# Records composed in place in a ring of three, with a group's indirect DMAs set apart

## The edit

`rec` and `pos` become rings of three, and the addition of the residual and the second normalisation write straight into the record; `x2`, `h2m` and the copies by DMA fall away, and the wait for a free record moves to VectorE's residual. The four indirect DMAs of a group are issued one at a time between GpSimd's other operations. The loops over the groups of GpSimd, TensorE and VectorE are written out (ScalarE's stays a loop). `signs` and `mags`, used only in the preparation, now lie in the ring.

```diff
--- before.py
+++ after.py
@@ -47,6 +47,7 @@
     REGION = T + P
     DUMMY = E * REGION
     SLOTS = NT + E - 1
+    RECS = 3
     RING = 6
     WHOLE = SLOTS // RING * RING
     HEAD = RING - 1
@@ -128,12 +127,10 @@
         o_sb = sb("o_sb", [P, TG * NC, 2, HD])
         oT = sb("oT", [P, TG, P])
         xb = sb("xb", [P, TG, D])
-        x2 = sb("x2", [P, TG, D])
         ln2_st = sb("ln2_st", [P, TG, 6])
         ln2_mv = sb("ln2_mv", [P, TG, 2])
         ln2_rs = sb("ln2_rs", [P, TG])
         h2 = sb("h2", [P, TG, D])
-        h2m = sb("h2m", [P, TG, D])
         h2T = sb("h2T", [P, TG, P])
         top = sb("top", [P, TG])
         lgd = sb("lgd", [P, TG, E])
@@ -147,22 +144,29 @@
         posf = sb("posf", [P, TG, E])
         posr3 = sb("posr3", [P, TG, E])
         posr = sb("posr", [P, TG])
-        pos = sb("pos", [P, TG], I32)
+        pos = sb("pos", [P, RECS, TG], I32)
         lg_sb = sb("lg_sb", [P, TG, E])
-        rec = sb("rec", [P, TG, R])
-
-
-        rec_last = phi[:, :, :, :].rearrange("p a b n -> p (a b n)")[:, 0:TG * R].rearrange("p (t r) -> p t r", t=TG)
-        pos_last = sb("pos_last", [P, TG], I32)
+        rec = sb("rec", [P, RECS, TG * R])
+        signs = rec[:, 2, 0:2 * B * D].rearrange("p (b j d) -> p b j d", b=B, j=2)
+        mags = rec[:, 1, 0:2 * B * D].rearrange("p (b j d) -> p b j d", b=B, j=2)
+
+        def rec_of(g):
+
+            if isinstance(g, int):
+                return rec[:, g % RECS, :].rearrange("p (t r) -> p t r", t=TG)
+            return rec[:, bass.ds(g % RECS, 1), :].rearrange("p a (t r) -> p (a t) r", t=TG)
+
+        def pos_of(g):
+            return pos[:, bass.ds(g % RECS, 1), :].rearrange("p a t -> p (a t)")
 
         def is_last(g):
             return isinstance(g, int) and g == NG - 1
 
         def x2_of(g):
-            return rec_last[:, :, D:2 * D] if is_last(g) else x2[:, :, :]
+            return rec_of(g)[:, :, D:2 * D]
 
         def h2m_of(g):
-            return rec_last[:, :, 0:D] if is_last(g) else h2m[:, :, :]
+            return rec_of(g)[:, :, 0:D]
 
 
         cnt = sb("cnt", [P, E])
...
-        ... s_rec = sem("s_rec"); s_gbs = sem("s_gbs"); s_scat = sem("s_scat")
+        ... s_gbs = sem("s_gbs"); s_scat = [sem(f"s_scat{i}") for i in range(RECS)]
...
@@ -252,26 +256,14 @@
 
             sp.wait_ge(c_dve, 1)
             sp.dma_start(sorted_rows[DUMMY:DUMMY + P, :], pad_rec[:, :]).then_inc(s_tail, 16)
-            def copy_record(g, first):
-
-                sp.wait_ge(s_h2, g + 1)
-                sp.sem_inc(seq_sp, 1)
-                if not first:
-                    sp.wait_ge(s_scat, 16 * TG * g)
-                sp.dma_start(rec[:, :, 0:D], h2m[:, :, :]).then_inc(s_rec, 16)
-                sp.dma_start(rec[:, :, D:2 * D], x2[:, :, :]).then_inc(s_rec, 16)
-
-            copy_record(0, True)
-            with sp.Fori(1, NG - 1) as g:
-                copy_record(g, False)
-
             sp.wait_ge(s_table, 1)
             for e in range(E // 2):
                 pad_region(sp, e)
             sp.wait_ge(s_table, 2)
             first_rows = [sp.value_load(row_i[0:1, s:s + 1], min_val=0, max_val=DUMMY) for s in range(RING)]
             sp.wait_ge(s_tail, 16 * (E + 1))
-            sp.wait_ge(s_scat, 16 * NT)
+            for i in range(RECS):
+                sp.wait_ge(s_scat[i], 16 * TG * ((NG - i + RECS - 1) // RECS))
 
             def load_slot(s, b):
                 row = sp.value_load(row_i[0:1, bass.ds(s, 1)], min_val=0, max_val=DUMMY)
@@ -385,49 +377,48 @@
                 pool.wait_ge(s_nm, g + 1)
                 if not first:
                     pool.wait_ge(s_h2t, g)
-                    pool.wait_ge(s_rec, 32 * g)
-                g_.tensor_tensor(h2m[:, :, :], h2[:, :, :], mod_bc[:, bass.ds(g // GB_, 1), 1, :].broadcast_to([P, TG, D]),
+                g_.tensor_tensor(h2m_of(g), h2[:, :, :], mod_bc[:, bass.ds(g // GB_, 1), 1, :].broadcast_to([P, TG, D]),
                                  ALU.add).then_inc(s_h2, 1)
 
             def build_scale(g, first):
                 pool.wait_ge(s_sc, g + 1)
-                if not first and not is_last(g):
-                    wait_then(s_scat, 16 * TG * g)
-                if is_last(g):
-                    pool.wait_ge(s_h2, NG)
-                to = rec_last if is_last(g) else rec
+                to = rec_of(g)
                 g_.tensor_copy(to[:, :, 3 * D:3 * D + 1], ids[:, bass.ds(g * TG, TG)].unsqueeze(2)).then_inc(s_ids, 1)
                 g_.tensor_tensor(to[:, :, 2 * D:3 * D], mod_bc[:, bass.ds(g // GB_, 1), 3, :].broadcast_to([P, TG, D]),
                                  score[:, :].unsqueeze(2).broadcast_to([P, TG, D]), ALU.mult).then_inc(s_gbs, 1)
 
-            def scatter(g):
-                pool.wait_ge(s_pos, g + 1)
-                pool.wait_ge(s_gbs, g + 1)
-                pool.wait_ge(s_ids, g + 1)
-                if is_last(g):
-                    pool.wait_ge(s_h2, NG)
-                else:
-                    wait_then(s_rec, 32 * (g + 1))
-                rows, rows_at = (rec_last, pos_last) if is_last(g) else (rec, pos)
-                for t in range(TG):
+            def scatter(g, tiles=range(TG)):
+
+                if 0 in tiles:
+                    pool.wait_ge(s_pos, g + 1)
+                    pool.wait_ge(s_gbs, g + 1)
+                    pool.wait_ge(s_ids, g + 1)
+                    pool.wait_ge(s_h2, g + 1)
+                for t in tiles:
                     g_.indirect_dma_start(out=sorted_rows[:, :],
-                                          out_offset=bass.IndirectOffsetOnAxis(ap=rows_at[:, t:t + 1], axis=0),
-                                          in_=rows[:, t, :], in_offset=None).then_inc(s_scat, 16)
+                                          out_offset=bass.IndirectOffsetOnAxis(ap=pos[:, g % RECS, t:t + 1], axis=0),
+                                          in_=rec[:, g % RECS, t * R:(t + 1) * R], in_offset=None).then_inc(s_scat[g % RECS], 16)
 
             def step(g, nxt=False, prev=False, prev2=False, prev3=False, firstp=False, firstp2=False):
                 if prev2:
                     norm2_scale(g - 2, firstp2)
                 if prev3:
-                    scatter(g - 3)
+                    scatter(g - 3, [0])
                 if prev:
                     residual_base(g - 1, firstp)
+                if prev3:
+                    scatter(g - 3, [1])
                 if nxt:
                     norm1_apply(g + 1)
+                if prev3:
+                    scatter(g - 3, [2])
                 if isinstance(g, int) and g == 0:
                     pool.wait_ge(c_wg, 3)
                     rsqrt(wg_n[:, 2:3], wg_n[:, 1:2], c_wgr)
                 if nxt:
                     split_lo(g + 1)
+                if prev3:
+                    scatter(g - 3, [3])
                 if isinstance(g, int) and g == 0:
                     setup_rows()
                 if prev2:
@@ -440,8 +431,7 @@
             step(0, nxt=True)
             step(1, nxt=True, prev=True, firstp=True)
             step(2, nxt=True, prev=True, prev2=True, firstp2=True)
-            step(3, nxt=True, prev=True, prev2=True, prev3=True)
-            with pool.Fori(4, NG - 1) as g:
+            for g in range(3, NG - 1):
                 step(g, nxt=True, prev=True, prev2=True, prev3=True)
             step(NG - 1, prev=True, prev2=True, prev3=True)
@@ -783,7 +773,7 @@
 
             step(0, False, False, True)
             step(1, True, False, True)
-            with pe.Fori(2, NG - 1) as g:
+            for g in range(2, NG - 1):
                 step(g, True, True, True)
             step(NG - 1, True, True, False)
@@ -1043,8 +1033,8 @@
             def residual(g):
                 dve.wait_ge(s_y, g + 1)
                 dve.wait_ge(s_xb, g + 1)
-                if not (isinstance(g, int) and g == 0) and not is_last(g):
-                    dve.wait_ge(s_rec, 32 * g)
+                if g >= RECS:
+                    dve.wait_ge(s_scat[g % RECS], 16 * TG * (g // RECS))
                 v.tensor_tensor(x2_of(g), (t_ps if is_last(g) else m_ps).rearrange("p (t d) -> p t d", t=TG), xb[:, :, :], ALU.add).then_inc(s_x2, 1)
 
             def norm2_stats(g):
@@ -1132,9 +1122,7 @@
 
             def position_out(g, first):
                 dve.wait_ge(s_pr, g + 1)
-                if not first and not is_last(g):
-                    dve.wait_ge(s_scat, 16 * TG * g)
-                v.tensor_copy((pos_last if is_last(g) else pos)[:, :], posr[:, :]).then_inc(s_pos, 1)
+                v.tensor_copy(pos_of(g), posr[:, :]).then_inc(s_pos, 1)
 
             def step(g, prev, prev2, nxt, first=False, firstp=False, firstp2=False):
                 for h in range(H):
@@ -1220,7 +1208,7 @@
             step(0, False, False, True, first=True)
             step(1, True, False, True, firstp=True)
             step(2, True, True, True, firstp2=True)
-            with dve.Fori(3, NG - 1) as g:
+            for g in range(3, NG - 1):
```

(6 more changed lines are left out.)

## The program it belongs to

```python
sa, ca, ga, sb, cb, gb = silu(c) @ wmod      # |ga|, |gb| at least 0.25
h = layernorm(x) * (1 + ca) + sa
q, k, v = split(h @ w_qkv.T)                  # 8 heads of 16
qp, kp = elu(q @ proj) + 1, elu(k @ proj) + 1     # 128 features a head
x = x + ga * ((block_attention(qp, kp, v)) @ w_out.T + b_out)
h = layernorm(x) * (1 + cb) + sb
gates = softmax((h @ w_red) @ wg_n.T); idx = argmax(gates); score = max(gates)
y = gelu(h @ w1[idx] + b1[idx]) @ w2[idx] + b2[idx]
x = x + gb * y * score
```

## The kernel as it stood

| | |
|---|---|
| time, median of 3 (lowest to highest) | 328.66 us (327.96 to 329.31) |
| span of the profiled execution | 351.6 us |
| TensorE (PE) busy | 303.9 us, 86% |
| VectorE (DVE) busy | 238.8 us, 68% |
| ScalarE (ACT) busy | 217.3 us, 62% |
| GpSimd (POOL) busy | 157.1 us, 45% |
| DMA | 23611 packets, 29.53 MB |
| indirect DMAs `sorted_rows<-rec` on GpSimd | 28, 996 ns each on the engine |
| copies by DMA into `rec` | 14, median 2.6 and 2.8 us from issue to landing |

### Its profile

How to read it: one execution, slowest core, us unless ns; L and a number is a source line. 1 busy time by engine, 2 the same in 40 slices (tenths; PEclk the granted TensorE clock), 3 DMA queues, 4 the chain that set the end, 5 groups by cost and what they waited for, 6 DMA issues and landing times. The chain is left out here.

```text
span 351.6 us, 12222 instructions
## 1 busy us (share of the span) xinstructions
PE 303.9 (86%) x4080; PEld 235.6 (67%) x4081; DVE 238.8 (68%) x762; ACT 217.3 (62%) x498; POOL 157.1 (45%) x169
## 2 busy tenths in 40 slices
PE   7887999999799799789979979667869999999970
PEld 3545767777576477567757757343349999999970
DVE  3778689899778548757936958874715666666660
ACT  2478499888678459649837959311116766776740
POOL 6103513534735732661680480575503455455451
PEclk9999699999989859969967999976989999999996
DMA  6993000200220210030040022023942544444400
GB/s 168 333 311 83 0 5 2 62 5 0 85 66 1 90 60 0 35 114 0 0 149 1 2 92 62 4 91 128 281 147 67 143 118 119 131 123 115 144 26 0
DMA packets 23611, 29.53 MB, mean 84 GB/s; under 512 B 2831, under 2 KB 18451, under 8 KB 23584
## 3 DMA queue, kind: packets, MB, share of 16 engines
q1 hardware_dynamic: 19712, 19.98, 20.2%
q0 software_dynamic: 3296, 8.41, 6.6%
q10 hardware_dynamic: 576, 0.79, 0.7%
HBM read 15.32 MB, written 10.64 MB: 74 GB/s over the span
## 5 line engine op out<-in xcount | busy, mean ns | idle before, releaser
L1005 DVE SCALAR_TENSOR_TENSOR phi<-ps,ebuf 128x512 f32<-128x512 f32 x128 | 82.2, 683 | 46.5 <-ACT ebuf L494 45.9
L490 ACT ACTIVATE ebuf<-ps 128x1024 f32<-128x1024 f32 x64 | 65.5, 1024 | 36.1 <-PE ps L682 32.7
L494 ACT ACTIVATE ebuf<-ebuf 128x512 f32<-128x512 f32 x128 | 74.3, 635 | 0.1
L680 PE MATMUL ps<-hT_hi,mix_lo 128*128 (+1 forms) x128 | 63.2, 494 | 9.0 <-DVE phi L1005 5.9
L462 POOL DMA_INDIRECT out<-yo,tok x39 | 40.0, 1025 | 51.3 <-DVE yo L1311 29.0
L593 ACT ACTIVATE gT<-ps,b_cols 128x128 f32<-128x128 f32 x156 | 44.6, 368 | 21.8 <-issue 14.2
L682 PE MATMUL ps<-hT_hi,mix_hi 128*128 (+1 forms) x128 | 54.9, 429 | 0.5 <-issue 0.3
L681 PE MATMUL ps<-hT_lo,mix_hi 128*128 (+1 forms) x128 | 54.8, 428 | 0.0
L835 PE MATMUL ps<-w_sb,gT 128*128 x312 | 41.3, 275 | 0.2 <-ACT gT L593 0.2
L680 PEld LDWEIGHTS ps<-hT_hi,mix_lo 128*128 128x128 f32 x128 | 26.1, 204 | 20.2 <-DVE phi L1005 6.9
L835 PEld LDWEIGHTS ps<-w_sb,gT 128*128 128x128 f32 x312 | 38.0, 192 | 0.4 <-issue 0.4
(11 more groups left out here) (170 smaller groups left out, 476.8 us busy)
## 6 DMA issues: line engine op xcount, KB each, us to landing
rin<-sorted_rows SPq DMA_DIRECT2D x39, 192.5 KB
w1b<-in_L_ffn_w SPq DMA_DIRECT2D x1, 2048.0 KB, 13.7
rec<-h2m SPq DMA_DIRECT2D x7, 256.0 KB, 2.6
rec<-x SPq DMA_DIRECT2D x7, 256.0 KB, 2.8
sorted_rows<-pad_rec SPq DMA_DIRECT2D x5, 192.5 KB
sorted_rows<-pad_rec ACTq DMA_DIRECT2D x4, 192.5 KB
out<-yo,tok POOLq DMA_INDIRECT x39
w1b<-in_L_ffn_b SPq DMA_DIRECT2D x1, 512.0 KB, 6.7
```

Of the source, the lines that this page charges most:

```text
L490: nc.scalar.activation(ebuf[:, h % 2, :, :], x_ps[h % 2], ACT.Relu, scale=-1.0).then_inc(s_neg, 1)
L494: nc.scalar.activation(ebuf[:, h % 2, j, :], ebuf[:, h % 2, j, :], ACT.Exp, scale=-1.0).then_inc(s_exp, 1)
L680: mm(x_ps[h % 2][:, j, :], mix_lo[:, j, h, :], hi, start=True, stop=False)
L1005: v.scalar_tensor_tensor(out=phi[:, h % 4, j, :], in0=x_ps[h % 2][:, j, :], scalar=0.0, in1=ebuf[:, h % 2, j, :], op0=ALU.max, op1=ALU.add ...
```

## Forecast, written ahead of the run

It took TensorE, VectorE and ScalarE, each nearly full until 240 us and passing heads to one another, as the bound. Sum: 328.7 - 12 - 1 - 2, about 314 us, stated as 315; range 303 to 327 us.

## Measured

The kernel now needs 2.3% less time.

| | before | after |
|---|---|---|
| time, median of 4 | 328.31 us (327.92 to 329.31) | 320.5 us (319.94 to 321.41) |
| span of the profiled execution | 351.6 us | 318.3 us |
| TensorE busy | 303.9 us | 281.8 us |
| VectorE, ScalarE, GpSimd busy | 238.8, 217.3, 157.1 us | 236.9, 216.5, 158.1 us |
| DMA | 23611 packets, 29.53 MB | 16234 packets, 26.09 MB |

The ratio of after to before is 0.9765, 95% interval [0.9735, 0.9796]: 7.8 us less. The two spans differ by 33 us, and 22 us of it are TensorE's busy time, for the same 4080 matmuls. After, span and time lie 2 us apart; before, the span was 23 us longer than the time. The profiled execution of before was no picture of its timed ones, and the first experiment takes another.

The account below looks back on a forecast made before the run.

Parts of the forecast that it names:

- The stall and the low clock: Groups from the fourth on: back-to-back indirect DMAs stall TensorE, then its clock falls; at most 28 us of span, 12 taken.
- Three full engines: Until 240 us TensorE, VectorE and ScalarE are each nearly full, so delaying one delays the end; no size of its own.
- Setting the indirect DMAs apart: GpSimd work of one to three microseconds between indirect DMAs lets TensorE catch up; carries the 12 us.
- Loops written out: Removes a branch per group, perhaps 0.5 us on each of four, some 2 us; makes TensorE's code longer.
- The tail: After the groups: the wait of 2.65 us for the record's copy goes; the later position limits the gain to about 1 us.
- The way to the other side: Each lone indirect DMA starves TensorE by itself, clock falling four times a group; 2 us on four groups, 337 us; slower 0.08.

Follow-up runs that it names:

- the first experiment: The kernel before, with no edit, profiled once more: 328.98 us, with a span of 327.2 us.

## Looking back

### Why the prediction was right in its direction and range, and wrong in its main term

**The main cause.** With the ring and the written-out loops kept, the changed kernel took 320.5 us, with a group's four indirect DMAs back to back ahead of the next group's first normalisation 325.59 us, and 321.4 us with the four back to back behind it. Four apart, but all ahead of it, took 324.55 us. What pays most is that GpSimd, which works in order, makes xn (the normalised rows of the next group, which TensorE turns next) before the third and fourth indirect DMA (each 0.96 to 1.06 us, with a pause of up to 0.30 us). With ring and loops kept and the four ahead of xn, TensorE waited 3.7 us for it over four groups (0.62 to 1.79 us each), and the groups, from ranking to ranking (the step in which TensorE counts a group's rows by expert), were 23.4 us apart once and 22.2 us three times. In the changed kernel the wait is gone and the same four distances are 21.6 to 21.8 us; the fifth, in which no xn is made any more, is 21.3 us with them ahead and 21.4 us in the changed kernel. The kernel before, with a span of 327.2 us, waited 3.5 us for xn and needed 113.42 us between the first and the sixth group's ranking, the changed one 108.14 us; 3.1 of those 5.3 us come with moving the indirect DMAs, 1.6 with the loops, 0.6 with the ring.

**The stall and the low clock (predicted 12 us).** This step failed. The prediction took from the profile that the indirect DMAs hold up TensorE's issue, with gaps of 0.56 us at every sixth load, and that the granted clock falls to 0.67 for 15 us behind it. Profiled again, the same kernel had neither: its clock was 1.00 over these groups and its span 327.2 us, not 351.6 us. Nor can its timed executions have held this loss, as 24 of them lie between 327.01 and 329.47 us. With the four back to back, before or behind xn, the changed kernel had no such gaps either. The prediction saw the warning, a span 23 us above the timed runs, and took 12 of the 28 us that it read there. The first profile has 138.89 us from the first to the sixth ranking, the second 113.42 us: these 25.5 us cover the whole difference of the two spans, 24.4 us, and so the 12 us were nothing that the change could give back. Why that one execution had the gaps, no run shows. The same execution hid the wait that counts: with groups 25 to 30 us apart xn was done 2.7 us or more before TensorE took it.

**Three full engines (the premise).** The prediction called TensorE, VectorE and ScalarE each nearly full until 240 us. In the profile that it read they were busy for 90%, 71% and 71% of 100 to 220 us; in the second profile it was 94%, 93% and 87% of 100 to 180 us. So the premise fits the timed kernel better than the profile that it was read from.

**Setting the indirect DMAs apart (predicted as what lets TensorE catch up).** Wrong mechanism, useful edit: with all four ahead of xn, apart took 324.55 us and together 325.59 us; with xn made early (two DMAs ahead of it apart, or none ahead and four together behind it) it was 320.5 and 321.4 us. So standing apart brought about 1 us at most, with intervals that overlap, and the place 4.1 to 4.2 us. The edit moved two of the four DMAs behind xn on its way to setting them apart, and that paid. That the time fell inside the predicted range is therefore in good part luck: the saving of 7.8 us came from steps that the prediction gave 3 us in all, or nothing, and not from the one that it gave 12. The order of GpSimd's work could have been asked: five microseconds of indirect DMAs stood between the second normalisation of one group and the first of the next.

**Loops written out (predicted 2 us).** The pauses were there, and the size was more than twice too high: alone the written-out loops gave 327.34 us beside 328.15 us, ratio 0.9969 [0.9949, 0.9988], 0.8 us, though 1.6 us in the traces between the first and the sixth ranking. In the trace TensorE's pauses at the start of a group (2.5 us in three of them) went, and waits of 1.9 us in all for the low part of the turned rows, hT_lo, which GpSimd makes, took part of their place (0.8 us of such waits stood there before). The Trainium skill, "Runtime: NRT & Kernel Launch", section "Instruction fetch mechanics", says that a taken branch whose target isn't loaded makes the engine wait for a fetch, which is why kernels prefer to be unrolled; the trace agrees in that pauses of 0.49 to 1.00 us stood at the loop's edge and are gone without the loop. Whether a fetch fills them, no run shows.

**The tail (predicted 1 us, from the copies into the record).** Near: GpSimd's wait of 2.66 us for the record's copy is gone, and the next thing waited for is VectorE's pos, 0.78 us. Between the sixth ranking and TensorE's first work in the expert stage 41.94 us became 40.35 us, 1.6 us less. Behind that GpSimd waits 1.41 us for VectorE's score before the last group's records; that this keeps the rest is argued and not shown.

**What the ring is for.** Of itself it brought 1.8 us: loops and ring together took 325.59 us, the loops alone 327.34 us. In their traces it is 1.8 us between the sixth ranking and the expert stage, the tail's gain, and 0.6 us over the groups; a lower clock early in the one execution takes some of it back. But the ring lets the indirect DMAs move: with them apart on a single record, in the kernel before, the copies into the record waited for the last of them and VectorE's residual for the copies (10.5 us in four groups), and the kernel took 344.86 us, 5% more. Apart from the tail, the prediction had this neither as a gain nor as a risk.

**The way to the other side, a slower kernel,** was that each lone indirect DMA would starve TensorE by itself. It didn't: the changed kernel's clock was 1.00 in all windows of 20 us from 80 to 200 us, and TensorE issued its small loads there without the gaps of 0.45 to 0.59 us.

### What to carry to other kernels

Compare the profiled execution's span with the timed runs before a mechanism is taken from it: where they differ by several per cent, profile again, since the costliest pattern on the page may be in no timed run. On an engine that works in order, ask for each long operation what stands behind it and who waits for that: moving slow work that nobody needs soon behind the short work that TensorE needs next was worth 4.1 to 4.2 us here by the medians (2.3 to 3.0 us in the traces of the groups), and spreading it out 1 us at most. A ring of buffers may be worth less by itself than the move that it makes possible.

### What the runs showed that was not expected

One profiled execution of the kernel before was 24 us longer than the other, with the same 23611 packets and the same instructions: in it TensorE issued its small loads in handfuls of one to six with pauses of 0.45 to 0.59 us while the indirect DMAs of a group ran, and the granted clock stood at 0.53 to 0.66 in windows of 10 us behind three of them. In the seven other traces, of this kernel, the changed one and the experiments, such handfuls were not seen once. The clock fell over the groups in one of them, the kernel with the DMAs apart on a single record, where TensorE waited up to 4.1 us at a time and the windows of 25 us had 0.86 to 0.91. So a pause of TensorE followed by a lower clock, which the prediction feared, does occur here: all five executions of that kernel had a mean clock of 0.910 to 0.929, where no other timed one was under 0.946.

An indirect DMA occupies GpSimd for 0.96 to 1.24 us over the groups, and back to back they start 1.26 us apart: with four of them ahead of it, xn came late by the 0.6 to 1.8 us that TensorE waited. The Trainium skill gives a first-byte latency of about 1 us for DMAs from GpSimd in "DMA: Bandwidth & Descriptors", section "Specifications". The time on the engine is of the same size, but no trace here shows the first byte.
